# One change to a token-mixing, attention and mixture-of-experts kernel: the loading queue waits for the shift matrices and the constants before it issues the rest

## The diff under test

SyncE waits for `perm` and for `cols`, both loaded by ScalarE's queue, between the texts of the first four images and the first part of `mats`. Nothing else differs: the same transfers are issued, on the same queues and in the same order.

```diff
                 sp.dma_start(h_text[:, 0:4, :], a["txt"][:, 0:4, :]).then_inc(t_in[0], 16)
+                sp.wait_ge(tok.perm_in, 16)
+                sp.wait_ge(tok.cols_in, 16)
                 sp.dma_start(mats[:, 0:3, :], a["mats"][:, 0:3, :]).then_inc(m_in, 16)
                 sp.dma_start(h_text[:, 4:B, :], a["txt"][:, 4:B, :]).then_inc(t_in[1], 16)
                 sp.dma_start(tok.patches[1][:, :, :], a["patches_b"]).then_inc(tok.p_in[2], 16)
```

## What the kernel has to compute

```python
main = patchify(x) @ W_main                       # 64 channels
xl, xr, yu, yd = the image shifted by 8 pixels left, right, up, down, each patchified, 16 channels each
tok = layernorm(concat([main, xl, xr, yu, yd])) * ln_g + ln_b
h = concat([tok, txt], axis=1)                    # (16, 164, 128)
h = h + attention(layernorm(h))                   # 8 heads, the best 25 keys of each query
h = h + experts(layernorm(h))                     # 64 routed, 6 chosen by each token, 2 shared
```

## Where the time went without the edit

| | |
|---|---|
| median of three runs | 747.75 us (745.9 to 749.09) |
| the profiled execution | 748.06 us |
| its span | 746.1 us, so 1.96 us lie around it |
| busy share of the span | TensorE 67%, VectorE 78%, ScalarE 61%, GpSimd 64% |
| granted TensorE clock, mean | 0.82 |
| DMA | 76.25 MB, mean 102 GB/s |

### Profiler output for the unedited kernel

The page is one execution under the profiler, slowest core; times in us unless marked ns, Lnnn a source line. Parts: engine busy times, 40 slices in busy tenths (PEclk is TensorE's granted clock), DMA queues, the critical chain, the costliest instruction groups (busy, mean ns, idle before and its releaser), DMA issues. The chain is left out here.

```text
span 746.1 us, 16789 instructions
## 1 busy us (share of the span) xinstructions
PE 499.7 (67%) x3164; PEld 406.6 (54%) x3165; DVE 584.1 (78%) x3045; ACT 456.6 (61%) x1568; POOL 475.8 (64%) x585
## 2 busy tenths in 40 slices
PE   4766665766656666665666565877777777678764
PEld 4544555554444544453554344766666776667553
DVE  3899999999989999899998363577657666676366
ACT  2468997887878878878788521455544554445310
POOL 3325344586786876868857775477777777777700
PEclk9977987667888777778775569899999999999985
DMA  8960082010010100101101552445444444444186
GB/s 281 192 107 2 2 352 114 11 44 30 28 44 23 42 29 21 37 23 37 39 17 55 176 181 64 132 129 144 138 116 134 133 132 123 126 136 126 54 279 232
DMA packets 57947, 76.25 MB, mean 102 GB/s; under 512 B 10705, under 2 KB 48146, under 8 KB 57010
## 3 DMA queue, kind: packets, MB, share of 16 engines
q1 hardware_dynamic: 42162, 49.31, 24.0%
q0 software_dynamic: 12096, 24.37, 9.5%
q10 hardware_dynamic: 3648, 2.14, 1.0%
HBM read 43.76 MB, written 32.01 MB: 102 GB/s over the span
## 5 line engine op out<-in xcount | busy, mean ns | idle before, releaser
L1758 POOL DMA_INDIRECT results<-arena,dest x186 | 179.5, 965 | 69.0 <-issue 48.3
L1422 POOL DMA_INDIRECT dispatch<-rec,rows_i x126 | 123.6, 981 | 36.6 <-issue 33.2
L556 PE MATMUL b_pt<-mats,arena 128*82 128x128 f32 x168 | 57.9, 359 | 123.0 <-POOL arena L1015 122.0
L556 PEld LDWEIGHTS b_pt<-mats,arena 128*82 128x82 f32 x168 | 25.6, 153 | 144.9 <-issue 140.4
L1134 DVE MATCH_REPLACE8 arena<-arena 128x164 f32<-128x164 f32 x336 | 101.6, 311 | 0.0
L1887 DVE SCALAR_TENSOR_TENSOR arena<-arena,before 128x64 f32<-128x64 f32 x186 | 40.6, 228 | 75.2 <-issue 46.3
L1015 POOL TENSOR_TENSOR arena<-arena 128x492 f32<-128x492 f32 x53 | 65.3, 1232 | 49.1 <-ACT arena L836 48.5
L1834 ACT ACTIVATE arena<-b_pt,arena 128x128 f32<-128x128 f32 x124 | 38.8, 364 | 94.4 <-PE b_pt L1793 39.2
L1123 DVE MAX8 arena<-arena 128x8 f32<-128x164 f32 x336 | 87.4, 314 | 0.0
L1783 PE MATMUL b_scores<-arena 128*128 128x128 f32 x496 | 67.4, 279 | 14.7 <-DVE arena L1871 12.9
L845 ACT ACTIVATE w_d<-b_pt 82x768 f32<-82x768 f32 x56 | 44.8, 799 | 43.8 <-PE b_pt L557 43.8
(11 more groups left out here) (317 smaller groups left out, 1388.9 us busy)
## 6 DMA issues: line engine op xcount, KB each, us to landing
arena<-dispatch SPq DMA_DIRECT2D x186, 96.5 KB
w_gu<-in_w_gu SPq DMA_DIRECT2D x6, 1408.0 KB, 14.3
dispatch<-zeros SPq DMA_DIRECT2D x1, 6176.0 KB, 35.7
arena<-results SPq DMA_DIRECT2D x8, 768.0 KB
w_d<-in_w_d SPq DMA_DIRECT2D x5, 704.0 KB, 10.2
results<-arena,dest POOLq DMA_INDIRECT x186
dispatch<-rec,rows_i POOLq DMA_INDIRECT x126
arena<-results SPq DMA_DIRECT2D x8, 216.0 KB
```

The costliest lines, as they stand in the source:

```text
L556: pe.transpose(b_pt[0:HK, 0, t, :], pr[:, 0:HK], ident[:, :])
L1422: po.indirect_dma_start(self.dispatch, bass.IndirectOffsetOnAxis(rows[0:m, t, k:k + 1], 0), rec[0:m, t, :], None).then_inc(sent, 16)
L1758: po.indirect_dma_start(results, bass.IndirectOffsetOnAxis(dest[:, j, t:t + 1], 0), y[:, j, t, :], None).then_inc(stored[j], 16)
```

## Expected

The late landing of cols, slowed by other loads, was taken to bound attention's start. Profiled 748.06 us less 2.73, with nothing lost to the wait, gave 745.33, and 0.31 lower for the median 745.0 us; range 742.5 to 748.6.

## Timing with the edit

Run time stayed within half a per cent, down by 0.33%.

The changed kernel takes 745.37 us (median of 20 runs, 743.14 to 748.14) against 748.0 us for the kernel before (median of 20 runs, 745.9 to 750.45). The ratio is 0.9967, with a 95% interval of 0.9956 to 0.9979: 2.6 us less, between 1.6 and 3.3. The forecast was 745.0. The profiled execution has 743.61 us and a span of 741.8.

The account below looks back on a forecast made before the run.

Parts of the forecast that it names:

- What bounds the start: Start of attention: the landing of cols at 10.43 us holds TensorE's shift some 3.1 us and GpSimd's gains.
- The landing: Load of cols: lands at 7.7 us, the middle of 6.7 and 8.64, instead of 10.43; gain 2.73 us.
- the first text holds it: Rival on the loads: cols lands with the four images' text at 8.64; gain 1.79 us, 746.0 us; chance 0.18.
- The estimate from the Trainium skill: Loads ahead of the wait: 2.0 us plus bytes over 436 GB/s puts the 1.50 MB landing near 6.4 us.
- The idle engines: DMA engines at the added wait: a wait between two groups of transfers leaves them idle for about 2.0 us.
- early-landing rival: Rival on the start: cols lands below 7.4, line 242 up to 0.6 us earlier; gain up to 3.6; chance 0.16.
- cap by the grid: In the early-landing rival: the shift cannot start before the grid at 7.87 us, so it gains 3.0 us at most.
- Which branch is later: Branches meeting at line 291: both follow by 2.73 us, memsets ending at 13.1, exponential 13.2, line 291 starting 13.3.
- I cost no change of it: TensorE's clock, 1.00 in both stretches of the loading: no change counted.
- The added wait: Two waits on SyncE until 7.8 us: delayed loads cost nothing; mats, taking 3.6 us, has 1.9 us to spare.
- zeroing `dispatch`: SyncE behind its ten issues, which end at 13.1 us: zeroing starts 0.3 us earlier and costs nothing.
- The sum against the timed runs: Whole kernel: profiled 748.06 less 2.73 gives 745.33; median 0.31 lower, so forecast 745.0 us, chance 0.50.

Follow-up runs that it names:

- e4: Kernel before with the two waits placed ahead of the texts of four images as well; ratio 0.9961 (0.9943 to 0.9980).
- e6: Changed kernel with GpSimd's later constants (thirteen of the router, two more memsets) filled behind its first normalization; 742.91 us, ratio 0.9935 to the kernel before.
- e12: Same kernel as e6, run again for more timed runs and a second profile; 742.82 us, ratio 0.9929 to the kernel before.
- the second pair: The second profiles of the kernel before (e10) and of the changed kernel (e11); first selection at 26.09 and 22.02 us.
- e8: Kernel before with one wait for the end of the shift in place of the two waits; ratio 0.9972 (0.9958 to 0.9986).
- e7: Kernel before, without the waits, with the same move of GpSimd's memsets as e6; ratio 0.9997 (0.9982 to 1.0013).
- e1: Kernel before with the two waits one place later, behind the first part of mats; ratio 0.9967 (0.9950 to 0.9983).
- e9: Kernel before with eight matmuls behind the projection whose result nobody reads; ratio 1.0003 (0.9986 to 1.0019).
- e2: Kernel before with the two waits behind the twelve texts, holding only patches_b and what follows; ratio 1.0006 (0.9990 to 1.0022).
- e3: Kernel before, no waits, with cols issued ahead of perm on ScalarE's queue; ratio 0.9996 (0.9979 to 1.0013).
- e5: Kernel before, no waits, twelve texts loaded by three issues in rows of 2048 bytes, not 6144; ratio 0.9991 (0.9977 to 1.0005).
- e10: Kernel before, unchanged, profiled a second time; cols lands at 10.6 us, first selection at 26.09 us.
- e11: Changed kernel, unaltered, profiled a second time; cols lands at 6.9 us, first selection at 22.02 us.

## Review

### Why the prediction was right, and where a step was off

- **What bounds the start.** Right: the landing of `cols` held both branches, and with it gone the start of attention moves, and the whole kernel with it.
- **The landing.** The term was mis-sized: 7.7 forecast, 7.12 and 6.9 measured, so 3.31 us gained and not 2.73. From 2 to 6 us the engines moved 351 GB/s and not the old 313, and the allowance for the landing was too wide: I had gone halfway to the first text's old landing of 8.64, but with less company the text itself came at 1.63 + 5.1 = 6.7. That rival (the first text holds it, 0.18) is out: text, perm and constants came down at 6.7, 6.9 and 7.1. The estimate from the Trainium skill ("DMA: Bandwidth & Descriptors", section Anatomy of one DMA, whose figures are for transfers that GpSimd issues) was 6.4, too early by 0.7 us. The idle engines that it led me to expect are there, 1.4 us of them, but nobody waited for what they could have moved. The time of landing is that of the early-landing rival (0.16), whose cap by the grid showed as well: the shift starts at 7.82, 3.18 us earlier and not 3.31, and e4 gains nothing with 6.4.
- **Which branch is later.** This step failed. I let both branches follow by the same amount, and let GpSimd's branch gain more where `cols` lands early. At the shift's start that held by a little (3.18 us against GpSimd's 3.33), but at its end it was the other way round: TensorE's branch had gained 3.96, since its shift and variance matmuls became shorter (the shift from 2.75 to 2.31 in one profile, to 1.49 in the other). Before, line 291 had started 0.42 us after the exponential's start, just as in e6 and e12, where no memset is in the way: the exponential's branch was the later one, by some 0.1 us. After, that distance is 0.93 and 1.59 us. So the memsets became what line 291 waits for, and the extra 0.6 us of that rival did not come until e6 moved them.
- **The clock.** "I cost no change of it" rested on a column that says 1.00 also where nothing was recorded, and it was wrong for TensorE's branch: its matmuls became shorter. The memsets hid most of that: the exponential ended 3.96 us earlier, line 291 started only 3.45 earlier. Had the matmuls kept their length, line 291 would have stayed behind the exponential, and the head start would have been that of the shift, 3.18 us by this estimate (3.32 in the second pair). So of the 3.50 us (4.07) in the place of 2.73, 0.45 (0.59) come from the earlier landing and 0.3 (0.75) from the clock.
- **The added wait.** Right in every consumer, with more room than I gave it: `mats` took 2.3 us and not 3.6, and e8 holds 2.4 us longer for nothing. SyncE was through its ten issues at 12.2 and not at 13.1, and zeroing `dispatch` from 12.24 disturbed nobody that the traces name.
- **The sum against the timed runs.** 2.73 forecast, 2.6 timed (1.6 to 3.3), and 3.5 in the profile's head start. That the total fits the forecast better than the head start does is luck and no merit of the working: the landing was undersized, and the timed gain came out below the head start. Later stretches vary by about 1 us per execution, 3.5 lies just outside the timed interval, and e7's profile was 2.1 us ahead where its timed runs were level. Over the change and the ten other versions and repeats that were timed (e1 to e9 and e12), the timed gain is below the head start of the profile nine times out of eleven, by 0.4 to 1.9 us, and by 0.7 on average over all. These comparisons share their runs of the kernel before in groups, so they are not independent, but they make a part given back later more likely than chance alone. Which stage gives it back, no run here shows.

### What to carry to other kernels

When a small transfer that everybody needs is slow, look at what the other queue sends beside its last packets, at the length of its rows as well as at its bytes: here the same bytes in rows a third as long brought the constants up to 1.6 us sooner, and holding them back altogether 3.3. Hold back what has slack, measured by its consumers' own start times, until the needed load has landed; e1 and e2 show that the place of the wait, one issue more or less, decides between most of the gain and little of it. And after removing a wait, look at what now stands beside the branch that moved: moving fifteen memsets was worth almost as much again in the timed runs, while the same move without the wait (e7) was worth nothing that they could tell.

### What the runs showed of the hardware

- The clock column says 1.00 also where the trace holds no record of the clock. In the profile before, the first record begins at 26.6 us, in the one after at 9.5. Where there is none, the durations of equal matmuls tell the level. Two matmuls of 328 columns took 1.46 us before, at 19.6, where the column says 1.00 without a record, and 1.46 us after, at 16.1, where it says 0.50 (the lower level, 1.2 GHz). In e6, with a recorded 1.00 (2.4 GHz) at 14.7, they took 0.82. Windows view, 20 to 22 us before and 13 to 20 us after:

```profile
20.00:22.00 2.00, 2.00 (x4) 0.76 (x3) 0.35 (x1) 0.53 (x1) 0.31 (x1) 1.00 1.06 184
```

```profile
13.00:20.00 7.00, 4.25 (x10) 2.35 (x9) 2.35 (x9) 2.61 (x7) 1.81 (x1) 0.50 1.06 311
```

- Held against these records, the length of the shift's ten matmuls falls into line in all fourteen profiles. Where the first record, a rise to 1.00, begins only after 26 us (before, e2, e3, e5, e10), they took 2.75 us. Where it begins at or ahead of the shift's start and the level holds (e1, e8, e9, e11), they took 1.47 to 1.49. Where it begins within the shift (after, e4, e6, e12), they took 1.92 to 2.43. In e7 it began ahead, at 8.1, but the clock fell to 0.50 at 11.5, within the shift: 1.80. In the five slow cases TensorE had waited 1.6 to 3.2 us for a load just before the shift, in the others 0.7 us at most; e7, with 2.66 us, is the one exception, so the pause goes with the low level but does not decide it alone.
- The same program's shift took 2.31 and 1.49 us in two executions, and 1.92 and 2.43 in e6 and e12, so when the clock rises differs from run to run. The Trainium skill ("TensorE: Matmul & The Clock Gate", Part 1) says the same of a kernel's first matmuls; these numbers agree.
- A 192 KB load that found the queues empty took 2.3 us from issue to landing, with the next load issued 0.4 us behind it, against 7.1 us in company.
